# The last query block transposed by VectorE in 32x32 squares and moved by DMAs; the expert stage joined to the routing stage without a barrier

## The chip, the core and the metric
The kernel runs on one core of one Trainium2 chip. The metric is the device time of one execution in microseconds (us). The engines of the core are TensorE (PE; PEld is its loading of weights), VectorE (DVE), ScalarE (ACT), GpSimd (POOL) and SyncE (SP), which here only issues DMAs. Each runs its own queue of instructions in order and waits on semaphores.

## What is computed
A transformer block with adaptive layer norm (AdaLN): causal attention over a compressed key/value latent, then a top-2 mixture of 8 experts, all in float32. The inputs are 4 sequences of 1024 tokens with 256 channels.

```python
h = _layernorm(x, axis=-1) * (1 + ca) + sa
x = x + ga * _L0_attn_ref(h, L0_attn_w_kv_down, L0_attn_w_kv_up, L0_attn_w_q, L0_attn_w_out)
h = _layernorm(x, axis=-1) * (1 + cb) + sb
x = x + gb * _L0_ffn_ref(h, L0_ffn_Wg, L0_ffn_gamma, L0_ffn_beta, L0_ffn_W1, L0_ffn_b1, L0_ffn_W2, L0_ffn_b2)
...
att = jnp.einsum('bqhd,bkhd->bhqk', q, k) * scale
att = jnp.where(causal, att, -jnp.inf)
att = jax.nn.softmax(att, axis=-1)
y = jnp.einsum('bhqk,bkhd->bqhd', att, v)
...
w, idx = jax.lax.top_k(scores, K)
h = jax.nn.relu(jnp.einsum('end,edf->enf', normed, W1) + b1[:, None, :])
out = jnp.einsum('enf,efd->end', h, W2) + b2[:, None, :] + xf[None, :, :]
```

There are 16 heads of 64 and 8 experts of 256 x 1024 x 256.

## The kernel before
There are four stages. opening normalises the tokens and makes the latent and the values (until about 111 us of the trace). attend does attention (until about 1168 us). after adds the output projection, the second norm, the routing, and writes each token's row to its experts' lists in DRAM (rows_d). experts goes through 71 tiles of 128 rows of these lists. attend and after share one block of the program; experts has a block of its own, with a barrier of all engines ahead of it.

**Attention** runs over 32 pairs n: 4 sequences x 8 pairs of heads. A pair has 16 units u, in order: query block i = u // 2 (128 queries) and head h = u % 2. Unit u has u // 2 + 1 key blocks. For each unit PE makes the scores (score), DVE the row maximum and a copy to SBUF (maximum), ACT the exponential into prob, a ring of four slots (exponent). PE must then have the probabilities with keys on the partitions: turn transposes each 128x128 block on PE into PSUM (p_t), and take copies groups of up to four blocks to probT, on DVE for odd units from 5 on, on ACT for the others. When both heads of a query block are there, values multiplies them by the values (p_y), and result copies that to yT. The transposes of a unit stand LAG = 2 units behind its scores, and the values 2 units behind these. So units 14 and 15 of pair n - 1 are transposed while units 0 and 1 of pair n are scored, and values of query block 7 (32 matmuls) stands behind unit 3 of pair n.

SP issues, for each pair (body in sync, line 683): load_values for pair n + 1, load_weights for n + 2, lay_out for n + 1 in two halves, 12 moves each, which copy q and k from the tile parts to where the scores read them, and spread_scales for n - 1 (a store and two loads with a wait between). A DMA issue holds the issuing queue until it is done.

**after** works in 8 groups of 512 tokens. POOL multiplies by the output gain (times_gain), writes names (name_rows) and sends 8 lots of rows per group to DRAM (send, indirect DMAs); DVE does norms, top-2, places and at the end the plan of the tiles (plan_e, plan_r); SP loads all second weights (w_all) and then writes nine blocks of padding rows.

**experts**: SP fetches the rows of a tile (L1434) and its first weights (L1436), PE transposes and multiplies, DVE and ACT do bias and ReLU, POOL adds the result to the output with an indirect DMA. Its buffers are new ones, allocated when those of attention are free.

Of the kernel before, what the change touches and what calls it, by code (L numbers as in the profile page):

```python
# [28 lines left out]
P = 128  # L29
# [94 lines left out]
def block_kernel(nc, x, wkd, wku, wq, wo, wg, gamma, beta, w1, b1, w2, b2, c, wmod, out):  # L124
    top = ExitStack()
    with top:
# [51 lines left out]
        with ExitStack() as mem:  # L178
# [3 lines left out]
            with ExitStack() as first:  # L182
# [11 lines left out]
            behind, early_loads, early_tile = after(  # L194
# [3 lines left out]
                               early_loads, early_tile)  # L198
            with nc.Block() as block:
                @block.sync  # L200
                def _(sp):
                    attention[0](sp)
                    behind[0](sp)

                @block.gpsimd
                def _(pool):
                    attention[1](pool)
                    behind[1](pool)

                @block.tensor  # L210
                def _(pe):
                    attention[2](pe)
                    behind[2](pe)

                @block.scalar
                def _(act):
                    attention[3](act)
                    behind[3](act)

                @block.vector  # L220
                def _(dve):
                    attention[4](dve)
                    behind[4](dve)

        experts(nc, sb, ps, sem, w1, w_all, w_in, rows_d, gain_d, outf, b2, ident, bias1, norm_g, norm_b,
                plan_e, plan_r)
# [326 lines left out]
ROUNDS = [(n + 3) // 4 for n in BLOCKS]  # L553
# [7 lines left out]
VALUES_LAG = 2  # L561
PROJECT_AT = (0, 2, 5, 7)
SCALES_AT = 11


def attend(nc, sb, sem, mem, shared, wq, wku, v_d, y_d, r_d, hT, latT, ident, causal, early_loads, early_tile):
# [17 lines left out]
    scales = cut.take(T)  # L584
    nmax = sb("a_nmax", [P, 2, UNITS], ctx=mem)
# [24 lines left out]
    scaled = sem("a_scaled")  # L610
    QK = 12 * DMA
# [27 lines left out]
    def sync(sp):  # L639
# [42 lines left out]

        def body(n, k):
            if not is_last(n):
                load_values(n + 1, 1 - k)
            if not (isinstance(n, int) and n >= NP - 2):
                load_weights(n + 2, k)
            if not is_last(n):
                lay_out(n + 1, 1 - k, 0)
                lay_out(n + 1, 1 - k, 1)  # L690
            if not is_first(n):
                spread_scales(n - 1)

# [6 lines left out]
        early_loads(sp)  # L700
# [11 lines left out]
    def tensor(pe):  # L712
# [47 lines left out]

        def values(n, k, i):
# [14 lines left out]
        def body(n, k):  # L776
            for u in range(UNITS):
# [3 lines left out]
                elif not is_first(n):  # L781
                    turn(n - 1, UNITS + u - LAG)
                if u % 2 == 1:
# [3 lines left out]
                    elif not is_first(n):  # L787
                        values(n - 1, 1 - k, QT + i)
# [9 lines left out]
        turn(NP - 1, UNITS - 2)  # L798
        values(NP - 1, 1, QT - 2)
        turn(NP - 1, UNITS - 1)  # L800
# [3 lines left out]
        values(NP - 1, 1, QT - 1)  # L804

    def scalar(act):
# [6 lines left out]
        def exponent(n, k, u):  # L813
# [3 lines left out]
            need(act, t_done, NR * n + FIRST_ROUND[u - 3] if u >= 4 else NR * (n - 1) + FIRST_ROUND[UNITS + u - 3])  # L817
# [16 lines left out]
        def body(n, k):  # L834
            for u in range(UNITS):
                if u >= LAG:
                    take(n, u - LAG)
                elif not is_first(n):
                    take(n - 1, UNITS + u - LAG)
# [7 lines left out]
        take(NP - 1, UNITS - 2)  # L847
        take(NP - 1, UNITS - 1)

    def vector(dve):  # L850
# [29 lines left out]

        def result(n, k, i):
# [16 lines left out]
        def body(n, k):  # L898
            for u in range(UNITS):
                if u % 2 == 0:  # L900
# [3 lines left out]
                    elif not is_first(n):  # L904
                        result(n - 1, 1 - k, QT + i)
                maximum(n, k, u)
                if u >= LAG:
                    take(n, u - LAG)
                elif not is_first(n):
                    take(n - 1, UNITS + u - LAG)  # L910
# [9 lines left out]
        both(dve, body)  # L920
        invert(NP - 1, 1)
        result(NP - 1, 1, QT - 3)
        take(NP - 1, UNITS - 2)
        result(NP - 1, 1, QT - 2)
        take(NP - 1, UNITS - 1)
# [6 lines left out]
def after(nc, sb, sem, mem, shared, xf, outf, y_d, wo, wg, w2, w_all, w_in, rows_d, hT, latT, ident, mhalf,  # L932
# [40 lines left out]
    padu = sb("c_padu", [P, E], U32, ctx=mem)  # L973
    tl = sb("c_tiles", [P, E], ctx=mem)
# [46 lines left out]
    padded = sem("c_padded")  # L1021
    ALL = TOP * G * DMA
# [30 lines left out]
    def sync(sp):  # L1053
# [5 lines left out]

        sp.dma_start(rows_d[E * REGION:E * REGION + P, :], pad[:, :]).then_inc(null_out, DMA)  # L1060
# [4 lines left out]
        sp.wait_ge(null_out, DMA)  # L1065
        sp.wait_ge(padded, E * DMA)

    def gpsimd(pool):
# [28 lines left out]
        for g in range(GROUPS):  # L1097
# [4 lines left out]
            times_gain(g)  # L1102
# [6 lines left out]
        for k in range(2):  # L1109
            pool.wait_ge(sent[k], ALL * GROUPS // 2)  # L1110

# [74 lines left out]
    def scalar(act):  # L1186
# [34 lines left out]
        for k in range(2):  # L1221
            act.wait_ge(base_out[k], DMA * GROUPS // 2)

    def vector(dve):
# [89 lines left out]
        def start_output(g):  # L1314
            k = g % 2
            dve.wait_ge(hb_done, g + 1)
# [27 lines left out]
        link(dve.reduce_sum(tl[:, :], more[:, :, :], AX_X))  # L1344
# [20 lines left out]
        link(dve.tensor_tensor(plan_r[:, :], rl[:, :], far[:, :], ALU.add))  # L1365

    return (sync, gpsimd, tensor, scalar, vector), early_loads, early_tile


def experts(nc, sb, ps, sem, w1, w_all, w_in, rows_d, gain_d, outf, b2, ident, bias1, norm_g, norm_b,  # L1370
# [3 lines left out]
    with ExitStack() as mem:  # L1374
        xg = sb("e_xg", [P, 2, PW], ctx=mem)
        xT = sb("e_xT", [P, KC, P], ctx=mem)
        w1_t = sb("e_w1", [P, 2, KC, F], ctx=mem)
        hT = sb("e_hT", [P, 2, FC, P], ctx=mem)
        ys = sb("e_ys", [P, 2, C], ctx=mem)
        yo = sb("e_yo", [P, 2, C], ctx=mem)  # L1380
        name = sb("e_name", [P, 4, 2], I32, ctx=mem)
        gate = sb("e_gate", [P, 2, 1], ctx=mem)
        gain = sb("e_gain", [P, 2, C], ctx=mem)
        b2_bc = sb("e_b2", [P, E, C], ctx=mem)
        p_x = ps("e_px", 512, mem)
        p_h = [ps(f"e_ph{k}", F, mem) for k in range(2)]
        p_o = ps("e_po", 512, mem)
        b2_in = sem("e_b2_in")
        x_in = [sem(f"e_x_in{k}") for k in range(2)]
        w1_in = [sem(f"e_w1_in{k}") for k in range(2)]  # L1390
        name_done = sem("e_name_done")
        gate_done = sem("e_gate_done")
        gain_in = [sem(f"e_gain_in{k}") for k in range(2)]
        xT_done = sem("e_xT_done")
        xT_ready = sem("e_xT_ready")
        h_done = sem("e_h_done")
        hT_lo = sem("e_hT_lo")
        hT_hi = sem("e_hT_hi")
        o_done = sem("e_o_done")
        s_done = sem("e_s_done")  # L1400
        y_done = sem("e_y_done")
        y_out = sem("e_y_out")

        def middle(eng, body):

            with eng.Fori(1, (ET - 1) // 2) as m:
                body(2 * m, 0)
                body(2 * m + 1, 1)

        def tiles(eng, body):  # L1410

            body(0, 0)
            body(1, 1)
            middle(eng, body)
            body(ET - 1, 0)

        def half(j, k):
            return j // 2 if isinstance(j, int) else (j - k) // 2

        def last(j):  # L1420
            return isinstance(j, int) and j == ET - 1

        with nc.Block() as block:
            @block.sync
            def _(sp):
                sp.dma_start(b2_bc[:, :, :].rearrange("p e c -> p (e c)"),  # L1426
                             b2.rearrange("e c -> (e c)").partition_broadcast(P)).then_inc(b2_in, DMA)

                def body(j, k):
                    row = sp.value_load(plan_r[0:1, ds(j, 1)], min_val=0, max_val=E * REGION)  # L1430
                    e = sp.value_load(plan_e[0:1, ds(j, 1)], min_val=0, max_val=E - 1)  # L1431
                    need(sp, xT_done, j - 1)
# [167 lines left out]
```

## Time and profile before

| | us |
|---|---|
| median of 3 runs | 1916.53 (1914.65 to 1918.57) |
| the profiled execution | 1914.28 |
| its span, first to last instruction | 1912.6 |
| mean granted clock of TensorE, share of full | 0.977 |

The page lists each engine's busy time, the costliest groups of instructions and who released a waiting engine. The timeline lists instructions in order of time, merged where they are of one kind; a number in brackets at the end of a row is the idle time before it and what ended it. The rows that matter stand further below.

### The profile page before, as it was taken

The numbers are of one execution on the slowest core, as the hardware profiler recorded it, in microseconds if no ns is written. First come the engines' busy times: TensorE is split into PE (matmuls) and PEld (weight loads), VectorE is DVE, ScalarE is ACT, GpSimd is POOL, SyncE is SP. The second block draws the span as 40 slices with busy tenths as digits, with TensorE's granted clock in tenths as the row PEclk, the third lists the DMA queues.
The fourth block names the chain that finished last, engine by engine and source line by source line (L and its number), as shares of the span: only waits on it lengthen the run. The fifth ranks groups of instructions, "written<-read, shape, count | busy, mean of one in ns | idle before, by whom it ended". The sixth has DMA issues, their size and how long they took to land. (4 is left out here: it accounts for less than half of the span.)

```text
span 1912.6 us, 46370 instructions
## 1 busy us (share of the span) xinstructions
PE 1804.8 (94%) x13484; PEld 1476.3 (77%) x13485; DVE 1095.2 (57%) x3467; ACT 832.7 (44%) x2023; POOL 420.8 (22%) x484
## 2 busy tenths in 40 slices
PE   6979999999999999999999998996199999999997
PEld 3438777777777777877777787885199999999997
DVE  4637676666666666767676663888333333333332
ACT  1336666666666666666666663232011111111111
POOL 1100101010101001010101011377434343443433
PEclk9989999999999999999999999998599999999999
DMA  4675565757565665656575754679567777777774
GB/s 151 249 211 131 143 164 131 175 128 170 139 159 139 158 151 148 159 138 162 133 173 128 171 136 144 215 235 324 178 181 197 194 202 195 196 201 192 201 195 117
DMA packets 240453, 330.56 MB, mean 173 GB/s; under 512 B 24256, under 2 KB 159276, under 8 KB 240272
## 3 DMA queue, kind: packets, MB, share of 16 engines
q1 hardware_dynamic: 213456, 279.54, 52.8%
q0 software_dynamic: 21312, 42.98, 11.5%
q10 hardware_dynamic: 5632, 7.40, 1.1%
q8 instruction: 25, 0.41, 0.1%
q14 instruction: 28, 0.23, 0.0%
HBM read 173.05 MB, written 57.03 MB: 120 GB/s over the span
## 5 line engine op out<-in xcount | busy, mean ns | idle before, releaser
L863 DVE CUSTOM_DVE_ANT_0 arena<-p_s,causal 128x640 f32<-128x640 f32 (+7 forms) x512 | 385.6, 753 | 302.7 <-issue 237.9
L742 PE MATMUL p_s<-qk 128*128 128x512 f32 (+2 forms) x1536 | 451.4, 403 | 0.9 <-DMA qk<-parts 0.9
L818 ACT ACTIVATE arena<-arena,a_nmax 128x640 f32<-128x640 f32 (+7 forms) x512 | 398.9, 779 | 59.3 <-DVE a_nmax L863 51.9
L742 PEld LDWEIGHTS p_s<-qk 128*128 128x128 f32 x1536 | 260.0, 189 | 110.9 <-issue 74.4
L757 PE MATMUL p_t<-ident,arena 128*128 128x128 f32 x2304 | 336.4, 273 | 0.1
L831 ACT COPY arena<-p_t 128x512 f32<-128x512 f32 (+3 forms) x448 | 191.5, 457 | 269.4 <-PE p_t L757 269.4
L771 PE MATMUL p_y<-arena 128*64 128x128 f32 x4608 | 308.1, 278 | 0.0
L707 POOL TENSOR_TENSOR arena<-arena 128x1024 f32<-128x1024 f32 x32 | 75.3, 2352 | 991.5 <-DMA arena<-row_scales 991.5
L757 PEld LDWEIGHTS p_t<-ident,arena 128*128 128x128 f32 x2304 | 272.5, 140 | 27.1 <-ACT arena L818 0.5
L1524 ACT ACTIVATE e_hT<-e_ph,channels 128x128 f32<-128x128 f32 x284 | 81.0, 368 | 467.8 <-PE e_ph L1484 467.8
L771 PEld LDWEIGHTS p_y<-arena 128*64 128x64 f32 x4608 | 246.3, 136 | 42.8 <-issue 42.2
L1484 PEld LDWEIGHTS e_ph<-e_xT,e_w 128*128 128x128 f32 x2272 | 266.7, 193 | 7.1 <-DVE e_xT L1537 2.3
L1484 PE MATMUL e_ph<-e_xT,e_w 128*128 128x128 f32 x2272 | 267.3, 276 | 3.0 <-DMA e_w<-in_L_ffn_W_dram 2.0
L1495 PE MATMUL e_po<-arena,e_hT 128*128 x1136 | 257.1, 379 | 1.4 <-DVE e_ys L1543 0.8
L1495 PEld LDWEIGHTS e_po<-arena,e_hT 128*128 128x128 f32 x1136 | 210.3, 190 | 27.7 <-issue 2.1
L1537 DVE TENSOR_SCALAR e_xT<-e_px,channels 128x128 f32<-128x128 f32 x142 | 51.8, 406 | 233.8 <-PE e_px L1473 233.8
L878 DVE COPY arena<-p_t 128x512 f32<-128x512 f32 (+1 forms) x320 | 178.5, 591 | 4.4 <-PE p_t L757 0.6
L1455 POOL DMA_INDIRECT out_dram<-e_yo,e_name x71 | 113.7, 1601 | 304.6 <-DVE e_yo L1549 304.6
L722 PE MATMUL p_p<-hT,a_wq 128*128 (+1 forms) x256 | 128.4, 625 | 7.8 <-DMA a_wk<-in_L_attn_w_kv_up_dram 6.4
L1120 PE MATMUL p_s<-again 128*128 128x256 f32 x512 | 117.6, 387 | 7.2 <-DMA again<-attended 7.2
L1120 PEld LDWEIGHTS p_s<-again 128*128 128x128 f32 x512 | 97.2, 193 | 20.3 <-issue 7.5
L885 DVE COPY arena<-p_y 128x128 f32<-128x128 f32 x256 | 73.5, 287 | 54.8 <-PE p_y L771 54.4
(155 smaller groups left out, 1486.7 us busy)
## 6 DMA issues: line engine op xcount, KB each, us to landing
qk<-parts SPq DMA_DIRECT2D x768, 128.0 KB, 2.9
e_w<-in_L_ffn_W_dram SPq DMA_DIRECT2D x71, 1024.0 KB, 8.4
values<-b_v SPq DMA_DIRECT2D x32, 512.0 KB, 2.9
arena<-values SPq DMA_DIRECT2D x32, 512.0 KB, 4.5
arena<-row_scales SPq DMA_DIRECT2D x64, 256.0 KB, 4.1
attended<-arena POOLq DMA_DIRECT2D x32, 512.0 KB, 2.9
again<-attended SPq DMA_DIRECT2D x16, 1024.0 KB, 6.0
e_xg<-expert_rows SPq DMA_DIRECT2D x71, 129.5 KB, 3.1
```

The costliest lines, as they stand in the source:

```text
L722: mm = pe.matmul(p_p[:, :], w_q[:, k, kc, :], hT[:, kc, ds(at, 512)], start=(kc == 0), stop=(kc == KC - 1))
L742: mm = pe.matmul(p_s[h][:, at:at + w], q_s[k][:, h, i * P:(i + 1) * P], keys[:, h, at:at + w], start=(part == 0), stop=(part == 1))
L757: mm = pe.transpose(p_t[:, (at % 2) * 512 + (j % 4) * P:(at % 2) * 512 + (j % 4 + 1) * P], prob[:, u % 4, j * P:(j + 1) * P], ident[:, :])
L771: mm = pe.matmul(p_y[h * D:(h + 1) * D, 0:P], vals[:, k, j, h * D:(h + 1) * D], probT[:, i % 2, h, j, :], start=(j == 0), stop=(j == i), s ...
L818: act.activation(prob[:, u % 4, 0:w], scor[:, u % 2, 0:w], ACT.Exp, scale=-1.0, bias=nmax[:, k, u:u + 1], accum_out=rsum[:, k, u:u + 1]).t ...
L831: act.copy(probT[:, i % 2, h, 4 * r:4 * r + blocks, :].rearrange("p j c -> p (j c)"), p_t[:, (at % 2) * 512:(at % 2) * 512 + blocks * P]). ...
L863: dve.tensor_tensor_reduce(out=scor[:, h, 0:w], in0=p_s[h][:, 0:w], in1=causal[:, T - w:T], scale=-SCALE, scalar=3e38, op0=ALU.add, op1=AL ...
L878: dve.tensor_copy(probT[:, i % 2, h, 4 * r:4 * r + blocks, :].rearrange("p j c -> p (j c)"), p_t[:, (at % 2) * 512:(at % 2) * 512 + blocks ...
L1120: mm = pe.matmul(p_o[g % 2][:, j * C:(j + 1) * C], y_t[:, j // 2, a, (j % 2) * P:(j % 2 + 1) * P], w_o[:, a, :], start=(a == 0), stop=(a = ...
L1455: pool.indirect_dma_start(outf[:, :], bass.IndirectOffsetOnAxis(ap=name[:, j % 4, 0:1].bitcast(U32), axis=0), yo[:, j % 2, :], None, bound ...
L1484: mm = pe.matmul(p_h[k][:, f * P:(f + 1) * P], w1_t[:, k, c, f * P:(f + 1) * P], xT[:, c, :], start=(c == 0), stop=(c == KC - 1))
L1495: mm = pe.matmul(p_o[:, 0:C], hT[:, k, f, :], w_all[:, ds(e, 1), f * C:(f + 1) * C].rearrange("p a n -> p (a n)"), start=(f == 0), stop=(f ...
```

## The change
**Attention.** Units 14 and 15 (query block 7, eight key blocks each) leave the path over PE's transposes. ROUNDS is 0 for them, so turn and take skip them. DVE transposes each unit's 128x1024 probabilities with two instructions of 128x512, in 32x32 squares that stay within their quarter of 32 partitions (turn_squares). The results go to free halves of prob and scor (pieces). Then 16 DMAs per head, 32 per pair, carry the pieces from partition quarter a to quarter b of a new tile, spread (move_squares), each 32 partitions by 256 numbers. last_values multiplies from spread; it has as many matmuls as before, and stands behind unit 4 instead of unit 3. On SP the sixteen moves of head 0 end a pair's issues and those of head 1 begin the next pair's; load_values moves between the two halves of lay_out. At the last pair early_loads is issued from inside the loop's body.

**Experts.** experts joins the shared block. Its tiles lie in memory of the earlier stages. SP loads the biases and the first weights of tile 0 ahead of the padding, and waits on the semaphores of padding and sends just before it fetches the first rows. The waits at the end of after are gone. The last group's times_gain moves from POOL to DVE. Every expert gets at least one tile in the plan (a maximum with 1).

```diff
-ROUNDS = [(n + 3) // 4 for n in BLOCKS]
+BY_BLOCKS = UNITS - 2
+ROUNDS = [(n + 3) // 4 if u < BY_BLOCKS else 0 for u, n in enumerate(BLOCKS)]
...
+SQ = 32
+QUADS = P // SQ
...
+LAST_VALUES_AT = 4
...
+    spread = sb("a_spread", [P, 2, QUADS, QT, SQ], ctx=mem)
+    pieces = [[prob[:, 0, T // 2:], prob[:, 1, T // 2:]], [prob[:, 2, T // 2:], scor[:, 1, T // 2:]]]
...
+        def move_squares(n, k, h):
+
+            if is_last(n):
+                sp.wait_ge(pv_done, QT * n)
+            sp.wait_ge(squares_done, 4 * n + 2 * h + 2)
+            for b in range(QUADS):
+                for a in range(QUADS):
+                    sp.dma_start(spread[b * SQ:(b + 1) * SQ, h, a, :, :].rearrange("p j q -> p (j q)"),
+                                 pieces[h][b // 2][a * SQ:(a + 1) * SQ, (b % 2) * QT * SQ:(b % 2 + 1) * QT * SQ]
+                                 ).then_inc(moved[k][h], DMA)
...
         def body(n, k):
+            if not is_first(n):
+                move_squares(n - 1, 1 - k, 1)
             if not is_last(n):
+                lay_out(n + 1, 1 - k, 0)
                 load_values(n + 1, 1 - k)
+                lay_out(n + 1, 1 - k, 1)
             if not (isinstance(n, int) and n >= NP - 2):
                 load_weights(n + 2, k)
-            if not is_last(n):
-                lay_out(n + 1, 1 - k, 0)
-                lay_out(n + 1, 1 - k, 1)
+            if is_last(n):
+                early_loads(sp)
             if not is_first(n):
                 spread_scales(n - 1)
+            if not is_last(n):
+                move_squares(n, k, 0)
...
+        def last_values(n, k):
+
+            for h in range(2):
+                pe.wait_ge(moved[k][h], MOVES * (half(n, k) + 1))
+            pe.wait_ge(y_copied, QT * n + QT - 1)
+            for j in range(QT):
+                for h in range(2):
+                    mm = pe.matmul(p_y[h * D:(h + 1) * D, 0:P].rearrange("p (a q) -> p a q", q=SQ),
+                                   vals[:, k, j, h * D:(h + 1) * D], spread[:, h, :, j, :],
+                                   start=(j == 0), stop=(j == QT - 1), skip_group_check=True)
+            mm.then_inc(pv_done, 1)
...
+        def turn_squares(n, h):
+
+            dve.wait_ge(exp_done, UNITS * n + BY_BLOCKS + h + 1)
+            if h == 0:
+                dve.wait_ge(t_done, NR * (n + 1))
+            else:
+                dve.wait_ge(squares_done, 4 * n + 2)
+            squares = prob[:, (BY_BLOCKS + h) % 4, :].rearrange("p (j b c) -> p b j c", b=QUADS, c=SQ)
+            for s in range(2):
+                dve.transpose(pieces[h][s].rearrange("p (b j q) -> p b j q", b=2, q=SQ),
+                              squares[:, 2 * s:2 * s + 2, :, :]).then_inc(squares_done, 1)
...
+        first_loads(sp)
         sp.dma_start(rows_d[E * REGION:E * REGION + P, :], pad[:, :]).then_inc(null_out, DMA)
...
-        sp.wait_ge(null_out, DMA)
-        sp.wait_ge(padded, E * DMA)
...
-            times_gain(g)
+            if g < GROUPS - 1:
+                times_gain(g)
...
-        for k in range(2):
-            pool.wait_ge(sent[k], ALL * GROUPS // 2)
...
+    def first_loads(sp):
+
+        sp.wait_ge(left["o_done"], 2 * GROUPS)
+        sp.dma_start(b2_bc[:, :, :].rearrange("p e c -> p (e c)"),
+                     b2.rearrange("e c -> (e c)").partition_broadcast(P)).then_inc(b2_in, DMA)
+        first_weights(sp, 0, 0, ds(0, 1))
```

On PE, at the start of pair 1 of the program (the other pairs are alike), before: p_s are scores, p_t transposes, p_y values. The first four rows are unit 3, then come the values of query block 7 and unit 4.

```order
L742 MATMUL p_s<-qk 128x256 [waits a_max_done]
L742 MATMUL p_s<-qk 128x256
L757 MATMUL p_t<-ident,arena 128x128 [waits a_pT_dve,a_exp_done]
L771 MATMUL p_y<-arena 64x128 [waits a_y_copied,a_pT_dve,a_pT_act]
L771 MATMUL p_y<-arena 64x128 x15
L742 MATMUL p_s<-qk 128x384 [waits a_max_done]
L742 MATMUL p_s<-qk 128x384
L757 MATMUL p_t<-ident,arena 128x128 [waits a_pT_act,a_exp_done]
L757 MATMUL p_t<-ident,arena 128x128
L742 MATMUL p_s<-qk 128x384 [waits a_max_done]
L742 MATMUL p_s<-qk 128x384
```

And now, from unit 3 on:

```order
L772 MATMUL p_s<-qk 128x256 [waits a_max_done]
L772 MATMUL p_s<-qk 128x256
L787 MATMUL p_t<-ident,arena 128x128 [waits a_pT_dve,a_exp_done]
L772 MATMUL p_s<-qk 128x384 [waits a_max_done]
L772 MATMUL p_s<-qk 128x384
L787 MATMUL p_t<-ident,arena 128x128 [waits a_pT_act,a_exp_done]
L787 MATMUL p_t<-ident,arena 128x128
L798 MATMUL p_y<-a_spread,arena 64x128 [waits a_y_copied,a_moved01,a_moved00]
L798 MATMUL p_y<-a_spread,arena 64x128 x15
L772 MATMUL p_s<-qk 128x384 [waits a_max_done]
L772 MATMUL p_s<-qk 128x384
```

The values of query block 7 (now L798, reading a_spread) moved behind the transposes of unit 4, and they wait for a_moved00 and a_moved01, the landings of all 32 moves.

On SP, in the loop, from one pair's spread_scales to the next pair's first issues, before:

```order
L675 DMA row_scales<-a_rinvT 16x128
L676 REGISTER_ALU
L680 DMA arena<-row_scales 64x8x128 [waits a_scaled,a_scales_out]
L680 ISA
L680 DMA arena<-row_scales 64x8x128
L60 REGISTER_ALU
L649 ISA [waits a_pv_done]
L649 DMA arena<-values 128x8x128
L60 REGISTER_ALU
L643 ISA [waits a_projected]
L643 DMA a_wq<-in_L_attn_w_q_dram 128x2x128
```

And now, where L703 is move_squares and L669 the moves of lay_out:

```order
L693 DMA arena<-row_scales 64x8x128
L700 ISA
L703 DMA a_spread<-arena 32x256 [waits a_squares_done]
L703 DMA a_spread<-arena 32x256 x15
L700 REGISTER_ALU
L703 DMA a_spread<-arena 32x256 [waits a_squares_done]
L703 DMA a_spread<-arena 32x256 x15
L670 ISA
L669 DMA qk<-parts 64x512 [waits a_low_done]
L669 DMA qk<-parts 64x512 x3
L675 REGISTER_ALU
L669 DMA qk<-parts 64x512 [waits a_low_done]
```

32 issues stand between the loads of the scales and the next lay_out, each sixteen behind a wait for DVE's transposes.

On SP, between the last padding store and the first fetch of rows for the experts, before:

```order
L1064 DMA expert_rows<-pad 128x259
L199 UNCONDITIONAL_BRANCH [waits c_padded,c_null_out]
L1424 UNCONDITIONAL_BRANCH [waits barrier_Pool_Activation_PE_DVE_SP_release]
L1426 DMA e_b<-in_L_ffn_b_dram 128x2048
L1430 TENSOR_LOAD plan_r
L1430 ISA x2
L1431 TENSOR_LOAD plan_e
L1431 ISA x2
L1434 ISA
L1434 DMA e_xg<-expert_rows 128x259
```

And now:

```order
L1123 DMA expert_rows<-pad 128x259
L1492 TENSOR_LOAD plan_e [waits c_plan_done]
L1492 ISA x2
L1485 ISA
L1485 DMA again<-in_L_ffn_W_dram 128x2x1024
L1488 TENSOR_LOAD plan_r [waits c_sent0,c_sent1,c_padded,c_null_out]
L1488 ISA x2
L1489 ISA
L1489 DMA again<-expert_rows 128x259
```

The barrier is gone; the biases stand further ahead, and the fetch of rows waits for the sends, the padding and the null block.

## Rows read from the trace of the kernel before

**Rows 1.** Two stretches: us; busy (count) PE, PEld, DVE, ACT, POOL; PEclk; DMA share; GB/s.
```profile
600.00:632.70 32.70, 32.70 (x279) 25.62 (x277) 21.93 (x74) 21.17 (x51) 2.93 (x2) 1.00 0.63 152
628.00:644.00 16.00, 16.00 (x123) 12.38 (x125) 11.54 (x36) 11.29 (x27) 0.00 (x0) 1.00 0.99 227
```

**Rows 2.** Timeline of PE in attention: start us, length us, engine, line, operation, tiles, count.
```profile
616.66 0.50 PE L742 MATMUL p_s<-qk 128*128 128x256 f32 x2
617.00 1.03 PE L757 MATMUL p_t<-ident,arena 128*128 128x128 f32 x8
617.87 1.88 PE L722 MATMUL p_p<-hT,a_wq 128*128 x4
...
619.83 1.04 PE L757 MATMUL p_t<-ident,arena 128*128 128x128 f32 x8
620.79 1.75 PE L771 MATMUL p_y<-arena 128*64 128x128 f32 x28
...
624.22 1.97 PE L771 MATMUL p_y<-arena 128*64 128x128 f32 x32
626.12 0.62 PE L742 MATMUL p_s<-qk 128*128 128x384 f32 x2
...
626.71 0.59 PE L742 MATMUL p_s<-qk 128*128 128x384 f32 x2
...
649.36 0.50 PE L742 MATMUL p_s<-qk 128*128 128x256 f32 x2
```

**Rows 3.** Timeline of DVE at the same pair's end.
```profile
648.39 1.15 DVE L878 COPY arena<-p_t 128x512 f32<-128x512 f32 x2
```

**Rows 4.** Timeline of SP, the engine that issues the DMAs, one pair.
```profile
626.51 0.40 SPq L649 DMA_DIRECT2D arena<-values  x1
...
628.22 15.40 SPq L656 DMA_DIRECT2D qk<-parts  x24
...
645.59 1.54 SPq L680 DMA_DIRECT2D arena<-row_scales  x2
659.29 0.39 SPq L649 DMA_DIRECT2D arena<-values  x1
```

**Rows 5.** Lines L656, L675, L306: issue ns min/median/max; us from issue to landing.
```profile
L656 SPq DMA_DIRECT2D qk<-parts x768: 467/597/1658, 119.3 to 1132.2; - x192
...
DMA to landing us min/median/max: 2.2/2.9/4.9
...
L675 SPq DMA_DIRECT2D row_scales<-a_rinvT x32: 344/418/1382, 185.7 to 1185.6; - x32
...
DMA to landing us min/median/max: 1.4/1.7/3.3
...
L306 SPq DMA_DIRECT2D values<-b_v x32: 332/332/402, 28.4 to 108.5; - x32
```

**Rows 6.** Timeline of PE after attention: the same sixteen matmuls twice.
```profile
1174.99 5.97 PE L1120 MATMUL p_s<-again 128*128 128x256 f32 x16 [7.17 <-DMA again<-attended]
...
1184.48 3.62 PE L1120 MATMUL p_s<-again 128*128 128x256 f32 x16
```

**Rows 7.** Stretches of time around these matmuls, columns as in rows 1.
```profile
1170.00:1180.00 10.00, 5.01 (x13) 4.11 (x14) 0.00 (x0) 0.00 (x0) 0.55 (x1) 0.66 1.03 351
1180.00:1200.00 20.00, 20.00 (x145) 17.44 (x144) 5.45 (x11) 1.07 (x2) 2.92 (x2) 1.00 0.47 138
```

**Rows 8.** Timeline of all engines before the expert stage.
```profile
1340.76 2.34 POOL L1083 TENSOR_TENSOR latT<-hT 128x1024 f32<-128x1024 f32 x1 [2.27 <-DVE again L1319]
...
1364.66 0.96 POOL L1093 DMA_INDIRECT expert_rows<-again,c_posu  x1 [0.30 <-issue]
...
1377.32 0.36 SPq L1434 DMA_DIRECT2D e_xg<-expert_rows  x1
...
1380.86 0.69 PE L1473 MATMUL e_px<-ident,e_xg 128*128 128x128 f32 x2 [33.30 <-DMA e_xg<-expert_rows]
```

**Rows 9.** List of DMA issues: median us from issue to landing.
```profile
expert_rows<-again,c_posu POOLq DMA_INDIRECT x64, 4.3
```

## What the change was predicted to do

> **What bounds the kernel now.** I read the busy times by stretch first. Inside one attention pair (a pair of heads) PE is busy 32.70 of 32.70 us, DVE 21.93, ACT 21.17, and the DMA engines 0.63 of the time [rows 1]. So attention goes at PE's pace. The timeline of PE gives a pair's length from one start of unit 0 to the next, 616.66 to 649.36 = 32.70 us, and the places that the change touches: eight transposes each for units 14 and 15 of the pair before, and the last query block's 32 matmuls by the values [rows 2]. The timeline of SP gives the second clock: its issues for one pair run from 626.51 to 647.13, 20.6 us, and then it waits until 659.29 [rows 4]. SP has 12 us to spare per pair, PE nothing. The third view is the timeline between the routing stage and the experts, where PE waits 33.3 us [rows 8].
>
> **Part 1, taken away.** PE loses the two groups of eight transposes: 617.00 to 617.87 and 619.83 to 620.79 [rows 2], 0.87 + 0.96 = 1.83 us a pair, all on the path today. Four copies of 128x512 out of PSUM go with them, two on ACT and two on DVE; neither engine bounds a pair.
>
> **Part 1, added.** DVE gets four transposes of 128x512 a pair. Its two copies of that size take 1.15 us, 0.58 each [rows 3]; I take that, and twice that as the other end, since no row shows a DVE transpose. Net, DVE gains two instructions or about 1.2 us on 21.9 of 32.7: hidden. The Trainium skill ("VectorE: DVE Perf Modes", The three transpose paths) states 311 ns for a 128x128 bf16 transpose on VectorE, as 32x32 blocks; four such would be an estimated 1.24 us for 128x512, near my upper end, and two of them on the path below would add about 1.3 us a pair.
>
> SP gets 32 moves a pair, each 32 partitions by 1 KB, and SP issues them one after another. What one issue costs decides everything. The 24 moves of q and k, 64 partitions by 2 KB, take 15.40 us back to back [rows 4], a spacing of 0.64 (0.597 plus a gap of 0.04). The 16-row store L675 takes 0.418, the 128-partition store L306 0.332 [rows 5], so 0.46 and 0.37 with that gap. No row shows 32 partitions. The ends are 0.37 and 0.64; I take 0.55, halfway between the 16-row and the 64-row case. While the q and k moves run, the DMA engines are busy 0.99 of the time [rows 1], so part of 0.64 may be data; a 32 KB move has a quarter of it, which is why I don't take the top.
>
> **Where they lie.** The moves are in a ring, not beside the work. last_values(n-1) stands behind unit 4 of pair n on PE and waits for all 32 moves of pair n-1. These wait for the squares, these for the end of pair n-1 on DVE. Everything else of pair n stands behind last_values on PE. Round the ring:
> - From the end of last_values to the end of the pair. The matmuls themselves are 624.22 to 626.12 = 1.90. Scores and transposes of unit 4, 626.12 to 626.71, now stand ahead; the rest is 626.71 to 649.36 = 22.65 [rows 2]. Together 24.55 us.
> - The squares. DVE finishes unit 13's copy at 649.54, 0.18 after the pair's end [rows 3], then makes two transposes, 1.15: 1.33 us. The second head's two are ready while SP still issues the first sixteen.
> - The moves: 31 spacings of 0.55 = 17.05 us to the start of the last, and its landing. Issue to landing is 1.7 us for L675's 8 KB and 2.9 for L656's 128 KB [rows 5]; I take 2.3.
>
> Sum 24.55 + 1.33 + 17.05 + 2.3 = 45.23 us. Seen from PE: it reaches last_values 626.71 - 616.66 - 1.83 - 1.90 = 6.32 us after the pair's start, the data come after 20.68, so it idles 14.4 us where it idled none. Queued behind that wait are units 5 to 15, on DVE the result copy of unit 5's turn and every maximum behind it, and on SP the values load. SP's own sum isn't the limit: 20.6 + 32 x 0.55 = 38.2 us, less than 45.2.
>
> The Trainium skill says ("DMA: Bandwidth & Descriptors", Rules for kernel authors) that many small transfers should be made one large one, since below 64 KB they are mostly overhead. That speaks against 32 moves of 32 KB; it gives no price that the sum needs.
>
> **The clock.** After an idle stretch of 7.17 us the sixteen matmuls of L1120 take 5.97 us, and 3.62 a little later [rows 6]. The granted clock of the ten microseconds around the first is 0.66, between its two levels of 1.2 and 2.4 GHz, and 1.00 around the second [rows 7]. So 2.35 us is the price of one such pause. Each pair would have one of 14 us, so 2.35 more: 47.58 us. It could be nothing if the clock stays up, or much more if it stays down (below). 47.58 - 32.70 = 14.88 us; last_values with its wait stands in the bodies of 31 pairs (all but the first): +461.3 us. The last pair's moves end about 20.7 us after its scores, where PE now has a 7.17 us pause and some 13 us of other work; I put nothing there, with 3 us either way.
>
> **Part 2, the experts.** Today the last send of rows starts at 1364.66 on POOL, the first fetch of rows is issued at 1377.32, and PE starts at 1380.86 [rows 8]. POOL loses the last multiplication by the gain, 2.27 of waiting and 2.34 of work ahead of the sends [rows 8], so the last send starts about 4.6 earlier, 1360.05. It lands 4.3 us later [rows 9]; with 0.8 for reading the plan the fetch is issued at about 1365.15 instead of 1377.32: -12.2 us. What could be late next: DVE's plan, longer by that multiplication and one small operation, and SP's padding stores, which the biases and first weights now precede. This is worth 8 to 14 us; I take 12.2.
>
> **Sum.** The profiled execution took 1914.28 us, 1.7 over its span and 2.3 under the median of the runs. 1914.3 + 461.3 - 12.2 = 2363.4 us.
>
> **Rivals.**
> - *The moves are hidden: faster.* If a move's issue cost next to nothing, last_values would find its data and only the 1.83 us would count: 31 x 1.83 = 56.7, so 1914.3 - 56.7 - 12.2 = 1845 us. Hidden fully it takes 1.33 + 31s + 2.3 below 6.32, a spacing s of 0.087 us; it stops being faster than before at s = (32.70 - 24.55 - 1.33 - 2.3) / 31 = 0.146. For it: SP idles 12 us of a pair. Against it: the cheapest of these rows is 0.332 and even that is more than twice the limit. The Trainium skill ("DMA: Bandwidth & Descriptors", Issuing engines are not separate DMA queues) says that the time to initiate a DMA is usually small relative to the DMA itself; by that rule this is the outcome. The trace says 0.597 of 2.9 us, and 32 of them in a row. Chance 0.04.
> - *The cheap issue.* With 0.37, landing 1.7 and no clock price, the ring is 24.55 + 1.33 + 11.47 + 1.7 = 39.05 us: +196.9, 2099 us; with the clock's 2.35, 2172. Chance 0.08.
> - *SP's total, not the ring,* if the waits overlap better than I see: 38.2 us a pair, +171, 2073 us. Chance 0.03.
> - *The clock stays low.* 5.97 / 3.62 = 1.65 on the 24.55 us gives 16.0 instead of 2.35: 61.2 us a pair, 31 x 28.5 = +884, 2786 us. For it: a pause in each pair. Against: in [rows 6] the fast matmuls come 9.5 us after the slow ones began. Chance 0.06.
> - *The forecast.* Chance 0.78, the last 0.01 for what I don't see. Its upper end: spacing 0.64 (19.84), landing 2.9, DVE transposes twice as long (+1.15), clock 2.35: 52.12 us, +602, 2504 us.
>
> **The numbers.** Predicted 2363 us. The range, 2150 to 2510, takes in the ends of issue cost, landing and transposes with the clock's price, and cuts off the rivals at either end. A measurement can tell 0.2% (3.8 us) from no change. Faster by more is the first rival alone, 0.04; within it 0.01; slower 0.95.
>
> **What would show it.** In the profile after: a pair of about 47.6 us; PE idle some 14 us ahead of last_values, released by a DMA into a_spread; issues of a_spread 0.55 apart and 32 in one run on SP; a granted clock of 1.2 GHz for some us in each pair; DVE transposes of 0.58; the first fetch for the experts 12 us nearer to the last send. The forecast is wrong if the issues come closer than 0.15 apart, or if squares are ready and moved before the pair ends.

## The result and the profile after

The changed kernel takes 2463.43 us (median of 4 runs, 2457.82 to 2465.82) against 1917.41 (1914.65 to 1918.57): ratio 1.285, 95% interval 1.282 to 1.287. Its profiled execution took 2465.82 us, with a span of 2464.2.

From the page of the profile after: the span, PE's busy time, the granted clock by slice, and the chain that ended last, by engine and by line.

```profile
span 2464.2 us, 45946 instructions
PE 1823.2 (74%) x12972; PEld 1481.8 (60%) x12973; DVE 1126.3 (46%) x3533; ACT 800.0 (32%) x1959; POOL 418.9 (17%) x483
PEclk9988888788877887788878888788898799999999
PE 52%; issue 17%; SPq 12%; DVE 5%; DMA 4%; ACT 2%; POOL 2%; DVEq 0%; ACTq 0%; POOLq 0%
L798 PE MATMUL p_y<-a_spread,arena 128*64 128x128 f32 x1024 | 115.7, 418 | 550.3 <-issue 550.3
```

No engine is a bound now: PE is busy 74% of the span. SP's issues hold 12% of the chain, and PE sat idle 550.3 us ahead of last_values (L798), 17.2 a pair. That is about the whole loss: the two profiled executions differ by 551.5 us.

Timeline of PE after, from one pair's start to the work behind last_values; it answers to [rows 2].

```profile
616.46 0.50 PE L772 MATMUL p_s<-qk 128*128 128x256 f32 x2
616.80 1.88 PE L752 MATMUL p_p<-hT,a_wq 128*128 x4
...
622.10 0.59 PE L772 MATMUL p_s<-qk 128*128 128x384 f32 x2
622.54 0.38 PE L787 MATMUL p_t<-ident,arena 128*128 128x128 f32 x2
640.29 3.24 PE L798 MATMUL p_y<-a_spread,arena 128*64 128x128 f32 x32 [17.37 <-issue]
643.46 0.62 PE L772 MATMUL p_s<-qk 128*128 128x384 f32 x2
```

Timelines of DVE and of SP, the same pair, and the view of line L703 (the moves); they answer to [rows 3 to 5].

```profile
615.50 1.15 DVE L919 COPY arena<-p_t 128x512 f32<-128x512 f32 x2
616.56 1.29 DVE L931 STREAM_TRANSPOSE arena<-arena 128x512 f32<-128x512 f32 x2
```

```profile
617.88 21.03 SPq L703 DMA_DIRECT2D a_spread<-arena  x32
639.06 7.58 SPq L669 DMA_DIRECT2D qk<-parts  x12
```

```profile
L703 SPq DMA_DIRECT2D a_spread<-arena x1024: 507/591/2244, 161.7 to 1745.2; - x171
...
  PE p_y L798: 550.3, 32
...
DMA to landing us min/median/max: 1.7/1.8/4.0
```

The ring is there as forecast: the squares are ready 0.03 us before SP issues the first move at 617.88, the 32nd is issued at some 638.3 and lands 2 us later, and PE goes on. The page names "issue" as what ended PE's idle time. The view of L703 names the real releaser: PE's p_y waited for it 32 times.

Windows of the same trace, columns as in [rows 1]: just after PE stopped, late in the pause, the first 2.7 us after it, and further on.

```profile
622.90:626.00 3.10, 0.02 (x1) 0.00 (x0) 1.16 (x5) 0.53 (x2) 0.00 (x0) 0.98 0.21 51
628.00:640.00 12.00, 0.00 (x0) 0.00 (x0) 0.00 (x0) 0.00 (x0) 0.00 (x0) 0.50 0.20 49
640.30:643.00 2.70, 2.70 (x26) 2.70 (x28) 0.00 (x0) 0.00 (x0) 0.00 (x0) 0.51 0.94 206
643.40:650.00 6.60, 6.60 (x38) 4.09 (x35) 3.73 (x14) 4.58 (x13) 0.00 (x0) 1.00 0.86 199
```

The granted clock is at 1.2 GHz (0.50) late in the pause and still there (0.51) in the first 2.7 us behind it; from 643.40 on it is at 2.4 GHz (1.00). last_values takes 3.24 us here, 3.61 on the mean of the pairs, instead of 1.97 [rows 2]; a run below, in which PE does not pause, gives the 1.97 back.

All engines between routing and experts, after; it answers to [rows 8].

```profile
1921.90 0.96 POOL L1150 DMA_INDIRECT expert_rows<-again,c_posu  x1 [0.30 <-issue]
1924.56 0.42 SPq L1485 DMA_DIRECT2D again<-in_L_ffn_W_dram  x1
1926.39 1.45 SPq L1489 DMA_DIRECT2D again<-expert_rows  x2
1930.61 0.66 PE L1556 MATMUL p_t<-ident,again 128*128 128x128 f32 x2 [20.90 <-DMA again<-expert_rows]
```

From the last send to the first fetch it is 4.5 us now, 12.7 before [rows 8]. This part gains; the other loses fifty times as much.

### The profile page after: what moved, and what is told of

Its sections match the earlier page's. It is cut to its first block, busy times and chain, and to the rows that moved or that the text cites. A ratio compares the mean times of both kernels' runs of the same rounds, so it can differ in the third digit from the quotient of the medians.

```text
span 2464.2 us, 45946 instructions
## 1 busy us (share of the span) xinstructions
PE 1823.2 (74%) x12972; PEld 1481.8 (60%) x12973; DVE 1126.3 (46%) x3533; ACT 800.0 (32%) x1959; POOL 418.9 (17%) x483
## 4 chain that ended last, share of the span: by engine, by line
PE 52%; issue 17%; SPq 12%; DVE 5%; DMA 4%; ACT 2%; POOL 2%; DVEq 0%; ACTq 0%; POOLq 0%
SPq L703 12%; PE p_s L1567 10%; PE p_s L772 10%; PE p_t L1578 10%; PE p_t L787 7%; PE p_y L813 5%; PE p_y L798 5%; PE p_p L752 3%; DMA a_spread<-arena 2%; PE p_p L755 2%; ACT arena L863 1%; DVE arena L919 1%; POOL expert_rows L1150 1%; DVE arena L931 1%; PE p_t L1556 1%
## 5 line engine op out<-in xcount | busy, mean ns | idle before, releaser
L798 PE MATMUL p_y<-a_spread,arena 128*64 128x128 f32 x1024 | 115.7, 418 | 550.3 <-issue 550.3
L798 PEld LDWEIGHTS p_y<-a_spread,arena 128*64 128x64 f32 x1024 | 104.7, 225 | 557.2 <-issue 557.2
L787 PE MATMUL p_t<-ident,arena 128*128 128x128 f32 x1792 | 275.0, 276 | 0.0
L1567 PEld LDWEIGHTS p_s<-again 128*128 128x128 f32 x2272 | 266.7, 193 | 6.2 <-DVE again L1622 1.4
L1567 PE MATMUL p_s<-again 128*128 128x128 f32 x2272 | 267.4, 276 | 2.0 <-issue 1.0
L1578 PE MATMUL p_t<-arena,again 128*128 x1136 | 257.6, 380 | 2.9 <-issue 2.1
L1608 ACT ACTIVATE again<-p_s,channels 128x128 f32<-128x128 f32 x284 | 81.0, 368 | 457.2 <-PE p_s L1567 457.2
L1578 PEld LDWEIGHTS p_t<-arena,again 128*128 128x128 f32 x1136 | 210.6, 190 | 29.8 <-issue 4.4
L1537 POOL DMA_INDIRECT out_dram<-latT,e_name x71 | 113.7, 1601 | 308.4 <-DVE latT L1634 294.4
L919 DVE COPY arena<-p_t 128x512 f32<-128x512 f32 (+3 forms) x256 | 137.3, 567 | 0.0
```

Source lines behind the costliest of these rows:

```text
L787: mm = pe.transpose(p_t[:, (at % 2) * 512 + (j % 4) * P:(at % 2) * 512 + (j % 4 + 1) * P], prob[:, u % 4, j * P:(j + 1) * P], ident[:, :])
L798: mm = pe.matmul(p_y[h * D:(h + 1) * D, 0:P].rearrange("p (a q) -> p a q", q=SQ), vals[:, k, j, h * D:(h + 1) * D], spread[:, h, :, j, :], ...
L919: dve.tensor_copy(probT[:, i % 2, h, 4 * r:4 * r + blocks, :].rearrange("p j c -> p (j c)"), p_t[:, (at % 2) * 512:(at % 2) * 512 + blocks ...
L1567: mm = pe.matmul(p_h[k][:, f * P:(f + 1) * P], w1_t[:, k, c, f * P:(f + 1) * P], xT[:, c, :], start=(c == 0), stop=(c == KC - 1))
L1578: mm = pe.matmul(p_o[:, 0:C], hT[:, k, f, :], w_all[:, ds(e, 1), f * C:(f + 1) * C].rearrange("p a n -> p (a n)"), start=(f == 0), stop=(f ...
```

## The experiments

**One part at a time.** The kernel before with the experts joined and attention untouched:

> Attention as before the change, experts joined without the barrier. By the prediction's second term: 12.2 us faster than before (bounds 8 to 14), so about 1905 us, a ratio of 0.9936. If the joint gave nothing because the fetch of rows waits for something else, the ratio is 1.000. In the trace: 4 to 5 us from the start of the last send to the first fetch of rows instead of 12.7.

1904.54 us, ratio 0.994 (0.993 to 0.996): 10.3 us faster, 12.2 expected. Timelines around the last group of routing, first of the kernel before, then of this one: PE's matmuls by the router, POOL's last send (before: [rows 8]), SP's fetch, PE's first transpose for the experts.

```profile
1338.43 3.58 PE L1151 MATMUL p_y<-latT 128*128 128x8 f32 x16 [1.16 <-ACT latT L1195]
```

```profile
1342.85 3.58 PE L1155 MATMUL p_y<-latT 128*128 128x8 f32 x16 [1.16 <-ACT latT L1199]
...
1364.86 0.96 POOL L1098 DMA_INDIRECT expert_rows<-again,c_posu  x1 [0.30 <-issue]
...
1369.75 1.47 SPq L1437 DMA_DIRECT2D again<-expert_rows  x2
...
1373.88 0.66 PE L1504 MATMUL p_t<-ident,again 128*128 128x128 f32 x2 [21.16 <-DMA again<-expert_rows]
```

Counted from the router's matmuls, the last send comes at 22.0 instead of 26.2 us, the fetch at 26.9 instead of 38.9 (-12.0), PE's start at 31.0 instead of 42.4 (-11.4). The fetch now waits 4.1 us for its rows instead of 3.5. The 1.1 us between PE's start and the total is inside the total's interval (8.4 to 14.4 us). The other part alone:

> The new attention with the experts behind their barrier as before. The trace of the changed kernel gives 50.42 us a pair against 32.70: 31 x 17.72 = +549 us. If the two parts add up, this is 2463 + 12 = 2475 us, a ratio near 1.291. If the joint had added cost of its own to attention, it is below 2463.

2472.39 us, ratio 1.290 (1.288 to 1.293). The loss is attention's. The parts add up: 2472.4 - 10.3 = 2462.1, measured 2463.4.

**Is it a ring, or does some engine's total set the pace?** Moving the wait two units further forward tells: in a ring everything between the wait and the pair's end counts.

```diff
-LAST_VALUES_AT = 4
+LAST_VALUES_AT = 2
```

> As the changed kernel, but last_values stands behind unit 2 instead of unit 4. Ring theory: units 3 and 4 and one projection, some 1.9 us of PE work (621.0 to 622.9 in the trace of the changed kernel), now stand behind the wait instead of ahead of it; the wait ends when it did, so a pair gets 1.9 us longer: 31 x 1.9 = +59 us, about 2522 us. Rival, that PE's, SP's or the DMA engines' total per pair sets the pace: no change, 2463 us.

2520.27 us, ratio 1.315 (1.312 to 1.319), as the ring had it.

**Is it SP's issuing or the data?** The second head's sixteen moves are issued by ACT, behind its unit 1.

```diff
-                move_squares(n - 1, 1 - k, 1)        # in sync
+                if u == 1 and not is_first(n):       # in scalar
+                    move_squares(n - 1, 1 - k, 1)
```

> As the changed kernel, but the 16 moves of the second head are issued by ACT's queue (behind its unit 1) instead of SP's. Ring theory, with issuing as its longest piece: 16 instead of 32 issues of 0.66 stand one behind the other, minus some 2 us for ACT's start behind SP's, so 8 us less: 42.4 us a pair, 31 x -8 = -248, about 2215 us. ACT's exponentials of unit 2 queue behind its issues, so it may be 2 us a pair worse (2280). If the DMA engines' bandwidth set the pace: no change, 2463 us.

2214.2 us, ratio 1.156 (1.153 to 1.159). Timelines of SP and of ACT's queue:

```profile
628.09 10.60 SPq L703 DMA_DIRECT2D a_spread<-arena  x16
```

```profile
630.14 0.53 ACTq L885 DMA_DIRECT2D a_spread<-arena  x1
630.69 10.26 ACTq L885 DMA_DIRECT2D a_spread<-arena  x15
```

The same bytes go the same ways, and the pair takes 42.3 us instead of 50.5: the last issue comes some 12 us after the first instead of 20.3. The Trainium skill ("DMA: Bandwidth & Descriptors", Issuing engines are not separate DMA queues) says that a second issuing engine saves only the time to initiate, usually small. It does save just that; here it was 8.2 us a pair.

PE now stops at another place: ACT's exponential of unit 2 stands behind ACT's sixteen issues, and PE's transposes wait for it. From the waits of PE (us in total, times, longest):

```profile
PE p_t L786 <- ACT arena L862: 273.4, 30, 9.5
```

Ahead of last_values itself it waited 21.0 us in total. The two waits end close together (in this pair at 642.04 and 643.04), so either of them alone would give about this pair's length.

The counterpart keeps the bytes and doubles the issues, each move cut into two of 16 KB:

> As the changed kernel, but each move is cut in two of half the columns: 64 moves of 16 KB a pair instead of 32 of 32 KB, the same bytes. If a fixed price per issue holds (0.656 us whatever the size), the moves take 63 x 0.656 = 41.3 us instead of 20.3: 71.4 us a pair, 2463 + 31 x 21.0 = 3114 us. If the spacing is the time of the data, the spacing halves and the time stays at 2463 us.

3093.59 us in its one run. View of its line of moves:

```profile
L705 SPq DMA_DIRECT2D a_spread<-arena x2048: 507/591/1402, 160.8 to 2374.3; - x187
...
DMA to landing us min/median/max: 1.7/1.8/3.2
```

Half the size, and the median issue is 591 ns in both, the landing 1.8 us in both. A spacing is 0.640 us against 0.656. Between these two sizes the price is of the issue, not of the data: the rival that the spacing is the time of the data (2463) is out.

**What does the clock take?** Matmuls whose results nothing reads fill the pause. They stand ahead of the wait for the moves and behind the wait for y_copied, which moves forward with them.

```diff
+            for j in range(FILL):
+                pe.matmul(p_y[:, 256:384], ident[:, :], ident[:, :], start=True, stop=True)
```

> As the changed kernel, but PE makes 140 matmuls of 128x128 into unused columns of p_y ahead of the wait for the moves (their results are used by nothing). At 0.118 us each, as the same form has in the expert stage, they fill 16.5 us of the 17.4 that PE idles. If the rest of the loss over the ring's pieces is the granted clock after the pause (last_values 3.61 instead of 1.97 us, what follows 23.28 instead of 22.7), a pair gets 2.2 us shorter: 2463 - 68 = 2395 us, and the mean granted clock rises from 0.862 to about 0.98. If the clock is not what slows them: no change, or slower.

2898.12 us, ratio 1.511: I had the price of the filling wrong. Timeline of PE with 140 of them:

```profile
616.08 31.43 PE L796 MATMUL p_y<-ident 128*128 128x128 f32 x280
647.44 1.97 PE L802 MATMUL p_y<-a_spread,arena 128*64 128x128 f32 x32
```

Each filling matmul is two records and takes 31.43 / 140 = 0.224 us, so they fill 14 us more than the pause. But last_values is back at 1.97 us, from 3.61 on the mean of the changed kernel's pairs, and what follows it up to DVE's first transpose takes 22.71 (where PE does not stop at the pair's start) instead of 23.28: together 2.2 us a pair, the price of the clock. Half as many should have turned that into time:

> As e_fill with 70 instead of 140 matmuls. The trace of e_fill shows 31.43 us for its 140, 0.224 each, so 70 fill 15.7 of the 17.4 us of the pause. e_fill's trace also shows last_values at 1.97 us and the rest at 22.71 us, 2.2 us less a pair than in the changed kernel, but its filling ran 14 us past the landing. Clock theory: 2463 - 31 x 2.2 = 2395 us. If the clock in the ring has another cause: 2463 us.

2481.43 us, ratio 1.295 (1.292 to 1.297), no gain. Timeline of PE:

```profile
621.68 0.50 PE L773 MATMUL p_s<-qk 128*128 128x256 f32 x2 [4.05 <-issue]
...
629.89 15.80 PE L796 MATMUL p_y<-ident 128*128 128x128 f32 x140
645.62 1.97 PE L802 MATMUL p_y<-a_spread,arena 128*64 128x128 f32 x32
```

PE stands 4.05 us on "issue" at this pair's start, so the filling begins later and ends after the data are there. From the waits of PE in this run, and its line of the queue that carries instructions, behind that of the changed kernel:

```profile
PE p_s L773 <- issue: 46.1, 13, 4.2
PE p_y L802 <- issue: 45.5, 18, 3.2
...
q8 instruction: 24, 0.39, 0.1%
q8 instruction: 147, 2.41, 0.4%
```

The stop comes 13 times, in every second pair, and a turn of the loop is two pairs long: it is where the loop begins again. The changed kernel's trace has no packet of q8 between 310 and 1600 us; this one has 113, of 16 KB each, and some of them run at each of the 13 stops (at 617.2 and 617.4 for the stop from 617.63 to 621.68). The run with 140 shows the same, 13 stops of 38.8 us in total and 180 packets. So the reading is that PE waits for its instructions, which the longer loop body makes it fetch again in every turn; no run varies the length of the body alone.

In the pairs between, the filling ended too early: PE still waited 2 to 3 us for the moves, and in many of them last_values took 3.4 to 3.7 us again. The moves were further apart too, 0.685 us against 0.656, which stays open. So the total doesn't confirm the 2.2 us; the two durations of the run with 140 do.

**Fewer issues.** A detour: each head's squares are stored to DRAM with two DMAs of 128 partitions and loaded again with four, 12 issues a pair instead of 32, and twice the bytes.

```diff
+            for s in range(2):
+                sp.dma_start(sq_d[h, :, s * 512:(s + 1) * 512], pieces[h][s]).then_inc(put[h], DMA)
...
+                sp.dma_start(spread[b * SQ:(b + 1) * SQ, h, :, :, :].rearrange("p a j q -> p a (j q)"),
+                             sq_d[h, :, b * QT * SQ:(b + 1) * QT * SQ].rearrange("(a c) m -> c a m", a=QUADS)
+                             ).then_inc(moved[k][h], DMA)
```

> As the changed kernel, but the squares go out to DRAM in two stores of 128 partitions a head and come back in four loads of 32 partitions a head: 12 issues a pair instead of 32, with a wait for the stores between. Ring theory: squares 1.33, the second head's stores out by 2.5, landed by 5, eight loads in 5.3, landing 2.5: the data come some 12 us after the pair's end instead of 23.7, PE idles 6 instead of 17.4, a pair takes 37 to 39 us, 2040 to 2110 us in all. If the number of issues is not the cause but the bytes: these double, so slower than 2463.

2104.27 us, ratio 1.097 (1.092 to 1.102). Timeline of SP, and PE's row of last_values:

```profile
633.19 2.41 SPq L705 DMA_DIRECT2D squares<-arena x4
635.97 4.95 SPq L710 DMA_DIRECT2D a_spread<-squares x8
```

```profile
L809 PE MATMUL p_y<-a_spread,arena 128*64 128x128 f32 x1024 | 113.4, 412 | 200.4 <-issue 200.4
```

359 us come back by issuing less while moving more. PE's wait is 6.3 us a pair, and the ring still binds.

**Out of the ring.** The same, with last_values behind unit 8, so that the data are there first, and with the values load behind both halves of lay_out. last_values needs counters of its own, since other results now pass it.

```diff
-LAST_VALUES_AT = 4
+LAST_VALUES_AT = 8
...
-            mm.then_inc(pv_done, 1)
+            mm.then_inc(last_done, 1)
```

> As e_through_dram, but last_values stands behind unit 8 instead of unit 4, with counters of its own, and the values load behind both halves of the q and k moves. Ring theory: PE reaches this place 13.5 us after a pair's start, the data are there after 12.6 (1.33 and the 11.3 from the first store to the last landing in the trace of e_through_dram), so PE never waits, and the removed transposes count at last: 30.87 us a pair, 1904.5 - 31 x 1.83 = 1848 us, a ratio of 0.965. The data 1 us later than that would cost 31 us. If a pair's pace were set by SP's sum (28.6 us) or DVE's, it would show a pair above 31 us.

1881.22 us (1879.05 to 1884.68), ratio 0.982 (0.980 to 0.983): faster than the kernel before, but 33 us short of my 1848. The pair takes 31.9 us, not 30.9. Timelines of SP, DVE and PE:

```profile
630.77 0.41 SPq L668 DMA_DIRECT2D arena<-values  x1
631.43 0.49 SPq L662 DMA_DIRECT2D a_wq<-in_L_attn_w_q_dram  x1
632.01 0.41 SPq L663 DMA_DIRECT2D a_wk<-in_L_attn_w_kv_up_dram  x1
632.61 0.38 SPq L694 DMA_DIRECT2D row_scales<-a_rinvT  x1
635.66 1.53 SPq L699 DMA_DIRECT2D arena<-row_scales  x2
```

```profile
617.39 0.29 DVE L962 COPY arena<-p_y 128x128 f32<-128x128 f32 x1 [3.19 <-DMA attended<-arena]
```

```profile
619.04 1.10 PE L770 MATMUL p_p<-latT,a_wk 128*128 x2 [0.64 <-DVE parts L917]
```

DVE sits 3.19 us waiting for the store of the attended rows, which follows the scales, and these stand on SP behind three loads. So I put them first:

> As e_late, with one thing moved: on SyncE the store and the broadcast of the scales (row_scales) of the pair before stand ahead of the loads of the values and of the weights instead of behind them. In e_late the store of row_scales was issued at 632.61 us and its broadcast 3.05 us later (1.73 us in the kernel before, where no load stood just ahead); GpSimd's product and the store of the attended rows come behind it, and VectorE's copy of the first result two pairs later showed 3.19 us of idle time that ended with that store, after which TensorE lost 1.04 us a pair (0.17 waiting for ScalarE, 0.23 and 0.64 for VectorE). Theory (that late store is what remains of the cost): the store is issued some 1.8 us sooner, the broadcast comes 1.8 us behind it instead of 3.05, together 3.1 us, the 3.19 us of idle time goes to about zero, and a pair takes 31.91 - 0.9 = 31.0 us: 1881 - 0.9 x 31 = 1853 us, ratio about 0.967. Rival (VectorE has simply more to do than a pair gives it, and the idle time only stands where it would be late anyway): 1878 to 1882 us, ratio 0.980 to 0.982.

1968.87 us, ratio 1.027 (1.025 to 1.029): slower than the kernel before, outside both theories. From the waits of PE:

```profile
PE p_p L768 <- DMA a_wk<-in_L_attn_w_kv_up_dram: 75.3, 30, 6.5
```

DVE's idle time was gone, but the weights now stood behind the scales' wait, were issued 2.8 us ahead of the next pair's start instead of 7.1, and PE waited 75.3 us for them, against 6.5 in e_late (the first pair's). I had costed the scales and not the loads queued behind them. Weights, scales, values is the third order:

> As e_late, with SyncE's order behind the lay-out now: weights of the pair after the next, store and broadcast of the scales, values of the next pair (e_late: values, weights, scales; e_late_scales: scales, values, weights). In e_late_scales VectorE's 3.19 us of idle time were gone as foreseen, but the loads of the weights stood behind the scales' wait for VectorE's last copy and came 5 us later, and TensorE waited 75.3 us in 30 pairs for the key weights. Pairs of e_late_scales without that wait take 31.5 to 31.6 us, and the undisturbed pairs of e_late 31.4 to 31.5, against its mean of 31.99. Theory (with the weights first and the values last, nothing waits for either load, since the values are first read 7.5 us into a pair): 31.5 us a pair, 1881 - 0.5 x 31 = 1866 us, ratio about 0.973. Rival (the values now come late in their turn, behind the same wait): slower than 1881 us, up to 1970.

1879.04 us, ratio 0.982 (0.980 to 0.983), hardly better than e_late, though a pair took 31.6 us instead of 31.9. From the waits of PE:

```profile
PE p_s L1201 <- DMA again<-attended: 7.0, 1, 7.0
```

PE was through with the last pair's units 11.7 us sooner (1139.7 against 1151.4) and the kernel ended 4.9 sooner: the edit had carried the early loads of the output stage (the attended rows) behind the scales too, and those cost 7.0 at the end. With them ahead again:

```diff
             if not (isinstance(n, int) and n >= NP - 2):
                 load_weights(n + 2, k)
+            if is_last(n):
+                early_loads(sp)
             if not is_first(n):
                 spread_scales(n - 1)
             if not is_last(n):
                 load_values(n + 1, 1 - k)
-            if is_last(n):
-                early_loads(sp)
```

> As e_late_order, with the experts' early loads in the last pair ahead of the scales again, as in e_late. In e_late_order pair 31 began 11.7 us sooner than in e_late (1139.9 against 1151.6 us), but the span was only 4.9 us shorter; TensorE then waited 7.0 us at the experts' first product for the attended rows (again<-attended), which e_late does not show. Theory (in the last pair the scales' wait holds those loads back): the 7.0 us go, 1879 - 7 = 1872 us, ratio 0.978. Rival (the loads depend on the rows of the last pairs, whatever stands ahead of them): 1879 us, ratio 0.982.

1867.53 us (1866.15 to 1870.94), ratio 0.975 (0.974 to 0.977), the best of all kernels here. The 7.0 us wait is gone. A window over one pair:

```profile
603.00:634.60 31.60, 31.43 (x269) 23.97 (x267) 23.00 (x76) 20.14 (x49) 2.95 (x2) 1.00 0.87 221
```

PE is busy 31.43 of 31.60 us at full clock: attention goes at PE's pace again, 1.1 us a pair faster. The removed transposes stood for 1.83 us [rows 2], and 30.9 was expected; why PE's own work shrank by less is open.

## Why the prediction came out as it did

Forecast 2363, measured 2463: inside the range of 2150 to 2510, by the mechanism of the forecast, 100 us above its value. The profiled executions differ by 2465.8 - 1914.3 = 551.5 us; the sum had 449.1.

- **The ring.** Right: last_values waits for the moves, and period = rest + squares + moves + landing. Means over the pairs: the pair's end to the first issue 1.43 (forecast 1.33), last_values to the pair's end with the clock's price 26.79 (24.55 + 2.35 = 26.90), landing 1.97 (2.3), 31 spacings 20.32 (17.05). Together 50.51 us against 47.58.
- **The step that failed: the spacing of the moves.** I took 0.55, halfway between the 16-partition and the 64-partition row, on the reasoning that part of 0.64 was data and that 32 KB has a quarter of it. It is 0.656, even above my upper end. A 32-partition move costs what a 64-partition one does, and the run with moves of half the size shows that from 16 to 32 KB size has no part in it. The error is 3.27 us a pair, 101 in all; the shorter landing gives 10 of it back. The row with the same kind of transfer (SBUF to SBUF, L656) should have been taken as it stood.
- **The clock.** Forecast 2.35 a pair from one pause before; measured 26.79 - 24.55 = 2.24 in the ring, and e_fill's durations give 2.2. The "clock stays low" rival is out: the granted clock is 1.00 from 643.40 on.
- **DVE's transposes.** 0.65 each, between my 0.58 and twice that; the second head's are hidden, the first head's began 0.11 us after the pair's end instead of 0.18, so the path is 0.1 us longer than forecast. The Trainium skill's price ("VectorE: DVE Perf Modes", The three transpose paths), 311 ns for 128x128 in bf16, scaled to 128x512, had given an estimated 1.24; these float32 ones took about half.
- **The last pair.** I put nothing there, with 3 us either way. PE waited 14.41 us for the last moves where it had waited 7.17 [rows 6]: 7.2 us more, a miss.
- **The experts.** 10.3 (interval 8.4 to 14.4) against 12.2: the fetch came 12.0 sooner as forecast, and the runs can't tell the total from the 12.2.
- **Rivals.** Hidden moves needed 0.087 us apart; they are 0.656. Even hidden, the removed transposes gave 1.1 us a pair in the last run, not the 1.83 of that rival. The cheap issue is out. SP's total never bound: SP was done with a pair before the next squares came.

The sum with measured terms: (50.51 - 32.70) x 31 = 552.1, + 7.2 - 10.3 = 549.0 us; measured 551.5. Of the rest, 1.9 us is the first pair, which took 31.93 instead of 30.03.

## What to carry to other kernels

Count a DMA by its issue when many stand in a row behind a dependence: take the spacing of the nearest transfer of the same kind from the timeline of the issuing queue, and don't discount it for size. Before putting a wait into a pipelined loop, write down the ring that it closes; the cure was fewer issues and a consumer placed behind the ring's length. The later place alone was not tried: an estimate from these rows has the 32 direct moves landed 1.43 + 20.32 + 1.97 = 23.7 us after a pair's start, and PE at unit 8's place after some 13.5 (the expectation of e_late), so PE would still wait some 10 us. And when an issue with a wait is moved on a queue, cost each issue that then stands behind it.

## What I had not expected of the hardware

- An issue of an SBUF-to-SBUF move takes 0.59 us (0.64 to 0.66 from start to start), the same for 16 KB and 32 KB over 32 partitions, and about that for 128 KB over 64 [rows 5]. Stores of 256 KB to DRAM from 128 partitions took 0.39, and loads of 128 KB from it into 32 partitions 0.43.
- A second issuing queue doubled the rate: SP at 0.67 and ACT at 0.68 us a move side by side.
- A pause of 17 us in every pair cost 2.2 us in the clock: the granted clock was 0.50 in its last 12 us and 0.51 in the first 2.7 us behind it.
- Filling matmuls of 128x128 float32 cost 0.224 us each. With 70 of them in the body PE stopped for 3.1 to 4.2 us at 13 turns of the loop, with packets of the instruction queue beside each stop, which the shorter body did not show.
